# Retention with the v-products at the front of tiles 3 to 7, transposes of tiles 4 and 5 ahead of qk of tile 2, z's statistics one tile later, and the first tokens split in pairs

## The chip, the cores and the metric

The kernel runs on one core of a Trainium2 chip. The metric is the device time of one execution in microseconds (us). A core has five engines that run their own instruction streams and meet at semaphores: PE (TensorE, matrix products and transposes), DVE (VectorE), ACT (ScalarE), POOL (GpSimd) and SP (SyncE, which here only issues DMA transfers). PE writes to PSUM, a memory of 8 banks of 512 float32 columns in 128 partitions; DVE and ACT read it from there.

## The reference

A macaron block on x of shape (2, 512, 256), that is 1024 tokens of 256 features. Constants, reshapes and the drawing of inputs are left out.

```
...
x = x + 0.5 * ffn(layernorm(x))          # moe0
x = x + attn(layernorm(x))               # retention and mlp
x = x + 0.5 * ffn(layernorm(x))          # moe1

def attn(x):
    h = rms(x, retn_norm_w)
    q, k, v, g = h @ q_w, h @ k_w * scaling, h @ v_w, h @ g_w
    qr, kr = theta_shift(q, sin, cos), theta_shift(k, sin, cos)     # 16 heads of 16
    qk = einsum('bhsd,bhtd->bhst', qr, kr) * mask                   # causal, decaying
    qk = qk / clip(abs(sum(qk, -1)), 1.0, None)
    o = rms(einsum('bhst,bhtd->bhsd', qk, v))
    x = x + (silu(g) * o) @ out_w
    h = rms(x, final_norm_w)
    return x + gelu(h @ fc1_w + fc1_b) @ fc2_w + fc2_b

def ffn(h):                              # 2 shared and 16 routed experts, top 8
    comb = top8_weights(sigmoid(h @ gate_w.T))
    return shared(h) + einsum('eth,te->th', (silu(h @ Wg) * (h @ Wu)) @ Wd, comb)
```

## The kernel before

The 1024 tokens are 8 tiles of 128 (T = 8), in two halves of 4 tiles (TH = 4), which are the two sequences. Every float32 product of the big matrices is made as three products of rounded parts (`three`, lines 500 to 508): high by high, low by high and high by low. A high part is a copy that ACT rounds to float32r; the low part is the difference, taken by DVE (tokens, hidden values) or POOL (weights).

The order of the work is written out by hand: each engine has one function per stage, and these call small helpers that wait on semaphores and issue a few instructions. An engine does its instructions strictly in that order, so one that waits holds up everything behind it on that engine.

**The start.** DVE takes statistics of tiles 0 to 3 and normalises them into y. PE transposes each tile as it comes (`transpose_first_tokens`, lines 514 to 524), with products of zeros (`zeros`, line 510) as filler between and behind. ACT rounds the transposed half, 512 columns at a time (`head_of_tokens`, L988), DVE takes the rest (`rest_of_tokens`, L1315), and PE makes the router's logits (`logits`, lines 680 to 690) and then the first expert's product (`gate_up`). DVE goes on to statistics and normalisation of tiles 4 to 7, and PE transposes those (L534) after the first expert product.

**moe0 and moe1** are loops over experts: PE makes gate and up products (512 columns) and down products (256 columns), ACT and DVE make the hidden values, SP loads weights two experts ahead.

**Retention** is a loop over tiles s = 1 to 7 on every engine (PE lines 928 to 964, DVE lines 1596 to 1640). For tile s, PE transposes the rotated heads of q and k (`heads_transposed`, L828), makes the tile's product of keys and values (`state_product`, L860; not for tiles 3 and 7, the last of a sequence), projects the output of tile s - 3 (`out_project`), makes q and k of tile s + 1 (`project` "qk"), the scores of tile s (`scores`, L844), the products of masked scores and values of tile s - 1 (`own_transposed`, L875, called v-products here), v and g of tile s + 1 (`project` "vg"), the numerators of tile s - 1 (`numerators`, L885 and L891) and the transposes of the gated output of tile s - 2 (`out_transposed`, L902). The v-products and the state product share PSUM bank 2.

DVE does for tile s: the low part of the transposed output of tile s - 3 (`rest_of_output`, L1543), the squares' sums of tile s - 2 (`under_root`, L1583 to L1586), masking and adding of the state (`keep_state` L1566, `add_state` L1575), the output of tile s - 3 (`add_output`, L1549), the rotation of q and k of tile s + 1 (`rotate`, L1536 and L1537), four masks of scores (`mask_scores`, L1555) and the scaling of heads of tile s - 2 (`scale_heads`, L1592), which waits for a power that POOL takes (`inverse_rms`, L1793). ACT moves results out of PSUM (`keep_v`, `keep_heads`, `keep_own`, `squares`, `head_of_output`). After tile 5's masks DVE takes statistics of three tiles of z, the output of the block.

Two transposes of pairs stand in between (`transpose_pair`, L544): normalised tiles 4 and 5 in tile 1, behind qk of tile 2, and tiles 6 and 7 in tile 2, ahead of qk of tile 3.

**The mlp** (lines 757 to 790) begins while the last tiles of retention are still being finished: `up(0)`, `out_project(5)`, `up(1)`, `numerators(7)` and so on.

## Time and profile before

| what | value |
|---|---|
| median of 3 runs | 449.6 us (449.58 to 450.15) |
| the profiled execution's own time | 449.7 us |
| its span, first to last instruction | 447.8 us |
| PE busy | 439.4 us, 98% of the span |
| DVE busy | 283.3 us, 63% |
| ACT busy | 210.3 us, 47% |
| POOL busy | 175.6 us, 39% |
| granted TensorE clock, mean | 1.000 of full speed |

The span is what the trace covers, and 1.9 us of the execution lie outside it. A share of busy time is an average over stages: PE is busy in nearly every slice, and its waits lie in few places. Ends of matrix products are modelled, so starts are the surer times.

### The profile page before, as it was taken

How to read it: one execution, taken by the hardware profiler on the slowest of the kernel's cores; microseconds unless marked ns; L12 is line 12 of the kernel's file. 1: busy time of each engine (PE TensorE's matmuls, PEld its weight loads, DVE VectorE, ACT ScalarE, POOL GpSimd, SP SyncE). 2: the span in 40 equal slices, each digit the busy share in tenths (PEclk: the TensorE clock that was granted, in tenths of full speed). 3: DMA queues.
4: the chain of work that ended last, by engine and by line, in shares of the span. 5: the costliest groups of instructions: out<-in, count | busy, mean ns of one | idle time of the engine just before them, and what ended most of it. 6: DMA issues, size and time to landing. Idle time of an engine off the chain costs nothing.

```text
span 447.8 us, 8531 instructions
## 1 busy us (share of the span) xinstructions
PE 439.4 (98%) x2818; PEld 372.2 (83%) x2818; DVE 283.3 (63%) x536; ACT 210.3 (47%) x391; POOL 175.6 (39%) x173
## 2 busy tenths in 40 slices
PE   8999999999999999999999999999999999999997
PEld 3788888888888897777777997978888888888886
DVE  5756755555555489967977686584555555554546
ACT  4773444343354333454376667764443443433431
POOL 5325522122124135587779765550222212212210
PEclk9999999999999999999999999999999999999999
DMA  8425343344735020000002233340434234334302
GB/s 264 119 52 164 110 129 101 98 121 163 232 118 123 31 70 3 1 1 1 2 1 70 75 100 98 113 118 3 137 101 126 98 91 133 95 98 132 98 20 95
DMA packets 46667, 41.49 MB, mean 93 GB/s; under 512 B 4320, under 2 KB 37360, under 8 KB 46640
## 3 DMA queue, kind: packets, MB, share of 16 engines
q1 hardware_dynamic: 46336, 40.92, 30.4%
q8 instruction: 16, 0.26, 0.2%
q10 hardware_dynamic: 304, 0.21, 0.2%
q14 instruction: 11, 0.09, 0.1%
HBM read 39.94 MB, written 1.18 MB: 92 GB/s over the span
## 4 chain that ended last, share of the span: by engine, by line
PE 89%; DVE 6%; POOL 2%; issue 1%; ACT 1%; DMA 1%; POOLq 0%; DVEq 0%; ACTq 0%
PE ps L502 27%; PE ps L504 26%; PE ps L506 26%; PE ps L844 2%; PE ps L875 2%; DVE y L1302 2%; PE ps L534 1%; DVE stats L1292 1%; DMA x<-in_x 1%; PE ps L885 1%; PE ps L828 1%; POOL f L1793 1%; POOL rstd L1690 1%; PE ps L891 1%; PE ps L860 0%
## 5 line engine op out<-in xcount | busy, mean ns | idle before, releaser
L502 PE MATMUL ps<-yT_hi,gu_hi 128*128 128x512 f32 (+1 forms) x292 | 115.7, 396 | 0.1
L506 PE MATMUL ps<-yT_lo,gu_hi 128*128 128x512 f32 (+1 forms) x292 | 114.8, 393 | 0.0
L504 PE MATMUL ps<-yT_hi,gu_lo 128*128 128x512 f32 (+1 forms) x292 | 114.8, 393 | 0.0
L1408 DVE TENSOR_TENSOR hT_lo<-hid,hT_hi 128x512 fp32r<-128x512 f32 x71 | 64.6, 910 | 68.6 <-ACT hT_hi L1106 63.0
L502 PE MATMUL ps<-d_hi,hT_hi 128*128 128x256 f32 x320 | 91.0, 284 | 0.0
L504 PE MATMUL ps<-d_hi,hT_lo 128*128 128x256 f32 x320 | 90.5, 283 | 0.0
L506 PE MATMUL ps<-d_lo,hT_hi 128*128 128x256 f32 x320 | 90.4, 283 | 0.0
L1714 POOL TENSOR_TENSOR d_lo<-raw_d,d_hi 128x256 fp32r<-128x256 f32 x48 | 38.8, 809 | 114.0 <-ACT d_hi L1017 114.0
L1706 POOL TENSOR_TENSOR gu_lo<-raw_gu,gu_hi 128x512 fp32r<-128x512 f32 x32 | 42.0, 1314 | 88.5 <-ACT gu_hi L1011 86.6
L1391 DVE TENSOR_TENSOR sw<-sg,bc 128x512 f32<-128x512 f32 x63 | 45.7, 725 | 44.7 <-ACT sg L1076 44.7
L1076 ACT ACTIVATE sg<-ps 128x512 f32<-128x512 f32 x71 | 42.3, 596 | 56.4 <-PE ps L506 55.6
L506 PEld LDWEIGHTS ps<-yT_lo,gu_hi 128*128 128x128 f32 x292 | 55.1, 189 | 12.5
L504 PEld LDWEIGHTS ps<-d_hi,hT_lo 128*128 128x128 f32 x320 | 61.1, 191 | 3.1
L502 PEld LDWEIGHTS ps<-d_hi,hT_hi 128*128 128x128 f32 x320 | 60.8, 190 | 3.2
L502 PEld LDWEIGHTS ps<-yT_hi,gu_hi 128*128 128x128 f32 x292 | 55.3, 189 | 9.8 <-issue 0.3
L504 PEld LDWEIGHTS ps<-yT_hi,gu_lo 128*128 128x128 f32 x292 | 55.4, 190 | 9.2
L506 PEld LDWEIGHTS ps<-d_lo,hT_hi 128*128 128x128 f32 x320 | 61.1, 191 | 0.0
L1106 ACT ACTIVATE hT_hi<-hid 128x512 fp32r<-128x512 f32 x62 | 38.8, 626 | 22.2 <-DVE hid L1395 21.3
L1395 DVE TENSOR_TENSOR hid<-sw,ps 128x512 f32<-128x512 f32 x63 | 43.3, 687 | 5.8 <-PE ps L506 0.6
L1017 ACT ACTIVATE d_hi<-raw_d 128x256 fp32r<-128x256 f32 x48 | 20.0, 416 | 55.6 <-PE ps L506 55.3
L1011 ACT ACTIVATE gu_hi<-raw_gu 128x512 fp32r<-128x512 f32 x32 | 20.1, 630 | 20.4 <-PE ps L506 20.4
L1793 POOL TENSOR_TENSOR f<-f_in,nhalf 128x16 f32<-128x16 f32 x8 | 23.4, 2919 | 8.0 <-DVE f_in L1586 8.0
(165 smaller groups left out, 608.1 us busy)
## 6 DMA issues: line engine op xcount, KB each, us to landing
bc<-comb_T SPq DMA_DIRECT2D x64, 256.0 KB, 3.5
raw_gu<-in_Wg SPq DMA_DIRECT2D x32, 128.0 KB, 3.0
raw_gu<-in_Wu SPq DMA_DIRECT2D x32, 128.0 KB, 2.9
raw_d<-in_Wd SPq DMA_DIRECT2D x32, 128.0 KB, 2.1
raw_gu<-in_fc_w SPq DMA_DIRECT2D x16, 128.0 KB, 2.2
raw_d<-in_fc_w SPq DMA_DIRECT2D x16, 128.0 KB, 2.2
x<-in_x SPq DMA_DIRECT2D x4, 256.0 KB, 3.6
cos_t<-in_cos_t SPq DMA_DIRECT2D x4, 256.0 KB, 4.0
```

The source lines that it names most:

```text
L502: nc.tensor.matmul(dst, w_hi, m_hi, start=start, stop=False, skip_group_check=True)
L504: nc.tensor.matmul(dst, w_lo, m_hi, start=False, stop=False, skip_group_check=True)
L506: last = nc.tensor.matmul(dst, w_hi, m_lo, start=False, stop=stop, skip_group_check=True)
L1011: nc.scalar.activation(gate_up_of(n, j)[0], raw_gu[:, j], ACT.Copy).then_inc(guhi_done, 1)
L1076: nc.scalar.activation(sg[:, j], ps[:, j, :], ACT.Silu).then_inc(act_done, 1)
L1106: nc.scalar.activation(hT_hi[:, j, hidden_slot(n, j, h, part)], hid[:, j], ACT.Copy).then_inc(hhi_done, 1)
L1391: nc.vector.tensor_tensor(sw[:, j], sg[:, j], bc[:, j, h, :], ALU.mult).then_inc(sw_done, 1)
L1395: nc.vector.tensor_tensor(hid[:, j], weighted[:, j], ps[:, 2 + j, :], ALU.mult).then_inc(hid_done, 1)
L1408: nc.vector.tensor_tensor(hT_lo[:, j, slot], hid[:, j], hT_hi[:, j, slot].bitcast(F32), ALU.subtract).then_inc(hlo_done, 1)
L1706: nc.gpsimd.tensor_tensor(lo.rearrange("p m c i -> p (m c i)"), raw_gu[:, j].rearrange("p m c i -> p (m c i)"), hi.rearrange("p m c i -> p ...
L1714: nc.gpsimd.tensor_tensor(lo, raw_d[:, j], hi.bitcast(F32), ALU.subtract).then_inc(dlo_done, 1)
L1793: nc.gpsimd.tensor_tensor(f[:], f_in[:], nhalf[:], ALU.pow).then_inc(f_done, 1)
```

## The change

It is a change of order in four places, without new arithmetic.

- **The start.** Tiles 0 and 1 are transposed into banks 4 and 5, tiles 2 and 3 into banks 6 and 7. ACT and DVE take them as two pairs of 256 columns (4 instructions of 256 in place of 2 of 512 on each), and the logits are made in two pieces of 256 columns (12 products in place of 6). Of the filler behind the transposes, 512 columns go. The gate's transposes move from bank 7 to bank 2.
- **Tile 1.** PE's transposes of tiles 4 and 5 go ahead of qk of tile 2.
- **Tiles 3 to 7.** PE's v-products of tile s - 1 go from behind the scores to the front, behind the heads' transposes and ahead of `out_project`; the state product goes behind qk. On DVE `keep_state` and `add_state` of tiles 4 to 6 go behind the four masks, and `scale_heads` ahead of them. The waits change with it: the v-products of tile t now wait for `keep_state` of tile t, the state product for `keep_own` of the tile before. The statistics of three tiles of z go from the end of tile 5 to tile 6, between `under_root` and `add_output`.
- **The mlp's begin.** PE does `out_project(5)` ahead of `up(0)`; DVE does `rest_of_output(5)` and `under_root(6)` ahead of `rest_of_tokens`.

```diff
@@ transpose_first_tokens
-                        last = nc.tensor.transpose(ps[:, ACC + k, t * P:(t + 1) * P], y[:, t, k * P:(k + 1) * P], ident[:])
-                        if t == TH - 1:
+                        last = nc.tensor.transpose(ps[:, ACC + KD * (t // 2) + k, t % 2 * P:(t % 2 + 1) * P],
+                                                   y[:, t, k * P:(k + 1) * P], ident[:])
+                        if t == 1:
+                            last.then_inc(first_yT, 1)
+                        elif t == TH - 1:
                             last.then_inc(yT_done, 1)
-                zeros(2 * D, D)
+                zeros(D)
...
+            def first_logits():
+
+                pe.wait_ge(glo_done, 1)
+                for piece in range(2):
+                    cols = slice(2 * P * piece, 2 * P * (piece + 1))
+                    for k in range(KD):
+                        if piece == 0:
+                            pe.wait_ge(first_ylo, k + 1)
+                        else:
+                            pe.wait_ge(ylo_done, k + 1)
+                        last = three(ps[0:E, ACC, cols], gT_hi[:, k, :], gT_lo[:, k, :], yT_hi[:, k, cols], yT_lo[:, k, cols],
+                                     k == 0 and piece == 0, k == KD - 1)
+                last.then_inc(logits_done, 1)
...
             def mlp():
+                out_project(T - 3)
                 up(0)
-                out_project(T - 3)
                 up(1)
...
@@ state_product
-                if t > 1:
+                if t >= 3:
+
+                    pe.wait_ge(oT_done, t)
+                elif t > 1:
                     pe.wait_ge(oT_done, t - 1)
@@ own_transposed
-                if t + 1 < T and (t + 1) % NCH < NCH - 1:
+                if t < 2:
                     pe.wait_ge(st_mul, states(t + 1) + 1)
-                elif t > 0:
+                elif t % NCH < NCH - 1:
+                    pe.wait_ge(st_mul, states(t) + 1)
+                if t > 0:
                     pe.wait_ge(oT_done, t)
@@ retention, tensor
                     heads_transposed(s)
-                    if s == NCH + 2:
-                        out_transposed(s - 3)
-                    state_product(s)
                     if s == T - 1:
                         last_tile(s)
                         break
-                    if s == 2:
-                        transpose_pair(6, 1, yT_done)
-                    if s >= 3:
+                    if s == NCH + 2:
+                        out_transposed(s - 3)
+                    if s < 3:
+                        state_product(s)
+                    else:
+                        own_transposed(s - 1)
                         out_project(s - 3)
-                    project(s + 1, "qk")
                     if s == 1:
                         transpose_pair(4, 3, pair_T)
+                    elif s == 2:
+                        transpose_pair(6, 1, yT_done)
+                    project(s + 1, "qk")
+                    if s >= 3:
+                        state_product(s)
                     scores(s)
-                    own_transposed(s - 1)
+                    if s < 3:
+                        own_transposed(s - 1)
                     project(s + 1, "vg")
...
+            def first_head_of_tokens():
+                for piece in range(2):
+                    cols = slice(2 * P * piece, 2 * P * (piece + 1))
+                    for k in range(KD):
+                        if piece == 0:
+                            act.wait_ge(first_yT, k + 1)
+                        else:
+                            act.wait_ge(yT_done, k + 1)
+                        nc.scalar.activation(yT_hi[:, k, cols], ps[:, ACC + KD * piece + k, 0:2 * P],
+                                             ACT.Copy).then_inc(yhi_done if piece else first_yhi, 1)
...
+            def first_rest_of_tokens(piece):
+                cols = slice(2 * P * piece, 2 * P * (piece + 1))
+                for k in range(KD):
+                    if piece == 0:
+                        dve.wait_ge(first_yhi, k + 1)
+                    else:
+                        dve.wait_ge(yhi_done, k + 1)
+                    nc.vector.tensor_tensor(yT_lo[:, k, cols], ps[:, ACC + KD * piece + k, 0:2 * P], yT_hi[:, k, cols].bitcast(F32),
+                                            ALU.subtract).then_inc(ylo_done if piece else first_ylo, 1)
...
@@ mlp, vector
+                rest_of_output(T - 3)
+                under_root(T - 2)
                 rest_of_tokens(2, 0, final_w, (0, ACC))
-                under_root(T - 2)
-                rest_of_output(T - 3)
                 add_output(T - 3)
@@ retention, vector
                     if 2 <= s < T - 1:
                         under_root(s - 2)
-                    if s % NCH < NCH - 1:
+                    if s == T - 2:
+                        statistics(2, z, range(TH - 1), added)
+                    if s < 3:
                         keep_state(s)
                         add_state(s)
...
-                    elif s == 2:
-                        scale_heads(0)
+                    if 2 <= s < T - 1:
+                        scale_heads(s - 2)
                     mask_scores(s, 0)
-                    if s < T - 1:
-                        mask_scores(s, 1)
-                    if s >= 3:
+                    if s == T - 1:
                         scale_heads(s - 2)
-                    if s == T - 1:
-                        mask_scores(s, 1)
+                    mask_scores(s, 1)
                     mask_scores(s, 2)
                     mask_scores(s, 3)
-                    if s == T - 3:
-                        statistics(2, z, range(TH - 1), added)
+                    if s > 3 and s % NCH < NCH - 1:
+                        keep_state(s)
+                        add_state(s)
```

Three places show how the instructions move. The first is PE at the start, from the second pair's transposes to the first expert product, before:

```order
L521 MATMUL ps<-ident,y 128x128 x4
L512 MATMUL ps<-cos_t 128x512
L512 MATMUL ps<-cos_t 128x256
L502 MATMUL ps<-yT_hi,gT_hi 16x512
L504 MATMUL ps<-yT_hi,gT_lo 16x512
L506 MATMUL ps<-yT_lo,gT_hi 16x512
```

and in the change (its lines are numbered otherwise: L504, L506 and L508 are the three products, L514 the filler, L523 the transposes; of the four groups of three logits the first two stand here):

```order
L523 MATMUL ps<-ident,y 128x128 x4
L514 MATMUL ps<-cos_t 128x256
L504 MATMUL ps<-yT_hi,gT_hi 16x256
L506 MATMUL ps<-yT_hi,gT_lo 16x256
L508 MATMUL ps<-yT_lo,gT_hi 16x256
L504 MATMUL ps<-yT_hi,gT_hi 16x256
L506 MATMUL ps<-yT_hi,gT_lo 16x256
L508 MATMUL ps<-yT_lo,gT_hi 16x256
```

A filler of 512 columns has gone, and the logits have half the columns and twice the number.

The second place is PE in tile 4, from the heads' transposes (L828) to the output's projection, with the semaphores waited for, before:

```order
L828 MATMUL ps<-ident,qkp 128x128 [waits qkp_done]
L828 MATMUL ps<-ident,qkp 128x128 x3
L860 MATMUL ps<-v,qkp 128x136 [waits oT_done,v_kept]
L860 MATMUL ps<-v,qkp 128x136
L502 MATMUL ps<-o_hi,aT_hi 128x256 [waits alo_done]
```

and in the change (L847 the heads' transposes, L899 the v-products):

```order
L847 MATMUL ps<-ident,qkp 128x128 [waits qkp_done]
L847 MATMUL ps<-ident,qkp 128x128 x3
L899 MATMUL ps<-att,v 32x128 [waits att_done,oT_done]
L899 MATMUL ps<-att,v 32x128 x3
L899 MATMUL ps<-att,v 32x128 [waits att_done]
L899 MATMUL ps<-att,v 32x128 x3
L899 MATMUL ps<-att,v 32x128 [waits att_done]
L899 MATMUL ps<-att,v 32x128 x3
L899 MATMUL ps<-att,v 32x128 [waits att_done]
L899 MATMUL ps<-att,v 32x128 x3
L504 MATMUL ps<-o_hi,aT_hi 128x256 [waits alo_done]
```

The sixteen v-products of tile 3 now stand between the heads' transposes and the output's projection; the state product comes later, behind qk.

The third place is DVE from the rotation in tile 5 to that in tile 6, before:

```order
L1537 TENSOR_TENSOR rot_s<-ps,sin_t 128x512
L1555 TENSOR_TENSOR att<-ps,causal 128x512 [waits av_done,score_done] x2
L1592 TENSOR_TENSOR o_n<-ps,f 128x256 [waits og_done,f_done]
L1555 TENSOR_TENSOR att<-ps,causal 128x512 [waits av_done,score_done] x2
L1292 BN_STATS stats<-z 128x6 [waits z_done] x3
L1295 BN_AGGR mv<-stats 128x2 [waits stats_done] x3
L1543 TENSOR_TENSOR aT_lo<-ps,aT_hi 128x256 [waits ahi_done]
L1583 TENSOR_REDUCE ssq<-sq 128x16 [waits f_done,sq_done]
L1584 TENSOR_SCALAR den<-sq 128x16
L1586 SCALAR_TENSOR_TENSOR f_in<-ssq,den 128x16 [waits post]
L1566 TENSOR_TENSOR st_new<-ps,blocks 128x272 [waits st_done,av_done,state_done]
L1575 TENSOR_TENSOR st<-st,st_new 128x272 [waits st_mul]
```

and in the change:

```order
L1588 TENSOR_TENSOR rot_s<-ps,sin_t 128x512
L1643 TENSOR_TENSOR o_n<-ps,f 128x256 [waits og_done,f_done]
L1606 TENSOR_TENSOR att<-ps,causal 128x512 [waits av_done,score_done] x4
L1617 TENSOR_TENSOR st_new<-ps,blocks 128x272 [waits st_done,av_done,state_done]
L1626 TENSOR_TENSOR st<-st,st_new 128x272 [waits st_mul]
L1594 TENSOR_TENSOR aT_lo<-ps,aT_hi 128x256 [waits ahi_done]
L1634 TENSOR_REDUCE ssq<-sq 128x16 [waits f_done,sq_done]
L1635 TENSOR_SCALAR den<-sq 128x16
L1637 SCALAR_TENSOR_TENSOR f_in<-ssq,den 128x16 [waits post]
L1332 BN_STATS stats<-z 128x6 [waits z_done] x3
L1335 BN_AGGR mv<-stats 128x2 [waits stats_done] x3
```

The state of the tile comes directly behind the masks, the scaling of heads ahead of them, and the statistics of z have passed the output's low part and the squares' sums.

## Rows read from the trace of the kernel before

**Rows 1.** The page: granted clock by slices, and the chain that ended last
```profile
PEclk9999999999999999999999999999999999999999
...
PE 89%; DVE 6%; POOL 2%; issue 1%; ACT 1%; DMA 1%; POOLq 0%; DVEq 0%; ACTq 0%
```

**Rows 2.** What PE waited for: total us, times, longest
```profile
PE ps L502 <- DVE aT_lo L1543: 1.0, 2, 0.5
```

**Rows 3.** Timeline of the start: start, length (us), engine, line, work, [idle before, releaser]
```profile
6.82 1.15 ACT L1011 ACTIVATE gu_hi<-raw_gu 128x512 fp32r<-128x512 f32 x2
...
8.53 1.46 PE L512 MATMUL ps<-cos_t 128*128 128x512 f32 x4
8.62 1.08 ACT L988 ACTIVATE yT_hi<-ps 128x512 fp32r<-128x512 f32 x2 [0.65 <-PE ps L521]
...
9.25 1.29 DVE L1315 TENSOR_TENSOR yT_lo<-ps,yT_hi 128x512 fp32r<-128x512 f32 x2 [0.95 <-ACT yT_hi L988]
...
11.47 0.40 PE L502 MATMUL ps<-yT_hi,gu_hi 128*128 128x512 f32 x1
...
13.67 1.79 DVE L1302 TENSOR_SCALAR y<-x,mv,rstd 128x256 f32<-128x256 f32 x4 [1.54 <-POOL rstd L1690]
...
14.32 0.41 PE L696 MATMUL ps<-ident,probT 16*128 16x16 f32 x4
...
15.52 0.77 PE L534 MATMUL ps<-ident,y 128*128 128x128 f32 x5 [0.30 <-DVE y L1302]
```

**Rows 4.** Timeline of tiles 1 and 2: instructions of 256 columns on ACT and DVE
```profile
180.49 0.84 ACT L995 ACTIVATE yT_hi<-ps,retn_w 128x256 fp32r<-128x256 f32 x2 [1.24 <-PE ps L544]
...
181.97 0.87 DVE L1325 SCALAR_TENSOR_TENSOR yT_lo<-ps,retn_w,yT_hi 128x256 fp32r<-128x256 f32 x2
```

**Rows 5.** Timeline of tile 1 around the pair's transposes, PE and DVE
```profile
177.56 2.47 DVE L1555 TENSOR_TENSOR att<-ps,causal 128x512 f32<-128x512 f32 x4
...
178.36 0.50 PE L502 MATMUL ps<-qk_hi,yT_hi 128*128 128x512 f32 x1 [0.22 <-ACT qkT L1221]
...
179.85 0.60 PE L544 MATMUL ps<-ident,y 128*128 128x128 f32 x4
180.38 1.15 PE L844 MATMUL ps<-bc,qkT 32*128 32x256 f32 x16
```

**Rows 6.** Timeline of tile 3: heads, low part of the output, its projection
```profile
192.20 0.60 PE L828 MATMUL ps<-ident,qkp 128*128 128x128 f32 x4
...
192.82 0.42 DVE L1543 TENSOR_TENSOR aT_lo<-ps,aT_hi 128x256 fp32r<-128x256 f32 x1 [0.71 <-ACT aT_hi L1243]
...
193.30 0.39 PE L502 MATMUL ps<-o_hi,aT_hi 128*128 128x256 f32 x1 [0.49 <-DVE aT_lo L1543]
```

**Rows 7.** Timeline of tiles 4 and 5: projections of output, rotation, state
```profile
201.49 0.38 PE L502 MATMUL ps<-o_hi,aT_hi 128*128 128x256 f32 x1
...
203.89 0.69 DVE L1536 TENSOR_TENSOR rot_c<-ps,cos_t 128x512 f32<-128x512 f32 x1 [0.81 <-PE ps L506]
...
209.67 0.38 PE L502 MATMUL ps<-o_hi,aT_hi 128*128 128x256 f32 x1
...
210.17 0.44 DVE L1566 TENSOR_TENSOR st_new<-ps,blocks 128x272 f32<-128x272 f32 x1
```

**Rows 8.** Timeline of tile 7: squares' sums on DVE, v-products on PE
```profile
225.28 0.42 DVE L1583 TENSOR_REDUCE ssq<-sq 128x16 f32<-128x256 f32 x1 [1.00 <-ACT sq L1250]
...
225.48 1.08 PE L875 MATMUL ps<-att,v 128*32 128x128 f32 x32
```

**Rows 9.** Timeline of the mlp's begin, PE, POOL and DVE
```profile
232.18 0.47 PE L502 MATMUL ps<-yT_hi,gu_hi 128*128 128x512 f32 x1
...
233.39 2.92 POOL L1793 TENSOR_TENSOR f<-f_in,nhalf 128x16 f32<-128x16 f32 x1 [1.79 <-DVE f_in L1586]
...
236.35 0.43 DVE L1592 TENSOR_TENSOR o_n<-ps,f 128x256 f32<-128x256 f32 x1 [0.33 <-POOL f L1793]
...
236.92 0.63 PE L885 MATMUL ps<-ident,oT 128*128 128x128 f32 x4 [0.85 <-DVE o_n L1592]
```

More of the change, by code:

```diff
@@ L971, in _ @@
             for k in range(KD):
-                last = nc.tensor.transpose(ps[:, 7, k * E:(k + 1) * E], gate[:, k * P:(k + 1) * P], ident[0:E, 0:E])
+                last = nc.tensor.transpose(ps[:, 2, k * E:(k + 1) * E], gate[:, k * P:(k + 1) * P], ident[0:E, 0:E])
             last.then_inc(gT_done, 1)
@@ L1276, in _ @@
             act.wait_ge(gT_done, 1)
-            nc.scalar.activation(gT_hi[:], ps[:, 7, 0:KD * E].rearrange("p (k e) -> p k e", e=E), ACT.Copy).then_inc(ghi_done, 1)
+            nc.scalar.activation(gT_hi[:], ps[:, 2, 0:KD * E].rearrange("p (k e) -> p k e", e=E), ACT.Copy).then_inc(ghi_done, 1)
             for j in range(2):
@@ L1449, in moe @@
                 if m == 0:
-                    rest_of_tokens(3 * m, 0)
+                    first_rest_of_tokens(0)
+                    first_rest_of_tokens(1)
                     statistics(3 * m, x, of_half(1), ready)
```

7 lines of the change are left out of this document (4 added, 3 removed).

## The prediction

> **What bounds the kernel now.** I read the page first: the chain that ended last is 89% PE, and the clock granted to PE is at its full level in all 40 slices [rows 1]. So the kernel is a row of PE instructions, and a change of order that adds none can gain only what PE waits for. The list of PE's waits comes next. Apart from the very start, where it waits for the input, it has few entries: the two longest together are the low part of the transposed output, two waits of 1.0 us in sum, the longer 0.5 [rows 2], so the other is about 0.5 too. The timelines then show where each wait lies and who was late: at the start PE waits for the router's tokens and again, 0.30 us, for the last normalised tile [rows 3]; in tile 1 it waits 0.22 for ACT's copy of the heads [rows 5]; in tile 3 the low part lands at 193.24, and the projection that needs it starts at 193.30 after 0.49 of idling [rows 6]; and at the mlp's begin the numerators of tile 7 wait 0.85 for DVE's scaling, which waited for POOL's power [rows 9]. Everything else on PE follows without a gap, so what PE gains early is carried to the end unless a later wait takes it back.
>
> **The change part by part.** Times are of the profiled execution, 449.7 us by its own clock; the median of the runs shown is 449.6, so a gain found in the one is taken off the other as it stands.
>
> *The start.* Before, ACT's first 512 columns begin at 8.62, when the last pair is transposed, and DVE's two low parts run from 9.25 to 10.54; the first expert product starts at 11.47 [rows 3]. In the change the first pair waits only for ACT, which rounds weights until 6.82 + 1.15 = 7.97 [rows 3]. A piece of 256 columns costs ACT 0.84 / 2 = 0.42 and DVE 0.87 / 2 = 0.43 [rows 4]. ACT has its first piece at 8.39, its second pair from 8.81, done at 9.65; DVE runs from 8.4 without a gap for 4 x 0.43 = 1.74 and ends at 10.14, 0.4 earlier than now. Those rows are of instructions that also scale by a weight; the plain subtraction of 256 columns that the change uses takes 0.42 alone [rows 6], and two plain ones of 512 take 1.29 [rows 3], so half of that, 0.65 a pair of pieces, is the floor: 8.4 + 1.29 = 9.69, 0.85 earlier. The rows thus put the price of splitting between 0 and 0.45 us on DVE. The Trainium skill (VectorE: DVE Perf Modes, section on the TRN2 errata) speaks against the split: each instruction pays a fixed 120 cycles from PSUM at 0.96 GHz whatever its width, which as an estimate is 0.25 us for two more instructions. By that rule the end would be 9.94, 0.6 earlier; by the rows' upper price 0.4. I take 0.5. PE's first expert product then comes about 1 us earlier, but that is not what PE keeps: the last normalised tile of the second half, at 13.67 + 1.79 = 15.46, gates the transposes that restart at 15.52 [rows 3], and its chain (statistics, POOL's root, normalising) begins behind DVE's low parts. It moves by DVE's 0.5, and PE waits there for the rest. **-0.5 us**, ends -0.2 and -1.0.
>
> *The pair in tile 1.* The transposes fill PE while ACT copies the heads, so the 0.22 wait [rows 5] is covered, and the scores follow qk without the 0.53 between 179.85 and 180.38. But the scores also need the four masks of tile 0, which end at 177.56 + 2.47 = 180.03 [rows 5]. They start at about 180.08 in place of 180.38: **-0.3**, and that is also the most; the other end is 0.
>
> *Tile 3.* The heads' transposes start at 192.20 and take some 0.5 [rows 6, 5]; the v-products now follow and take 1.08 at most [rows 8], to about 193.75. The low part is there at 193.24, so the projection does not wait. Before, projection started at 193.30 and the v-products' 1.05 came later; now 193.75 includes them. Gain 1.05 - 0.45 = **-0.6**, the 0.49 of the row and a handover; the other end is -0.3, if masks of the tile before arrive late.
>
> *Tiles 4 and 5* have no wait now, and gain nothing.
>
> *Tile 6.* The second 0.5 [rows 2] goes likewise, since the statistics of z no longer stand ahead of the low part on DVE. But the v-products of tile 5 now wait for that tile's `keep_state`, behind the masks; I put this at 0.2 (the sum of the ring is below, in the rival). **-0.3**, ends -0.5 and 0.
>
> *Tile 7.* Here the change makes a wait. DVE idled 1.00 us before 225.28 [rows 8], so it had finished tile 6 at 224.28. Now z's statistics, `keep_state` and `add_state`, two of 0.44 [rows 7], lie in this tile's run. PE comes 1.2 earlier by the terms above, so its own v-products, before over at 225.48 + 1.08, end near 225.4 [rows 8]. DVE finishes the masks perhaps 0.4 earlier, at 223.9, adds 0.88 for the state, 0.42 and two small instructions that I put at 0.3 for the squares' sums, and 0.42 for the low part [rows 7, 8, 6]: 225.9. **+0.5**, ends 0 and +0.9. What is queued behind the waiting projection is the last tile's scores.
>
> *The mlp's begin.* The projection goes ahead of `up(0)`, which before started at 232.18 [rows 9], and on DVE the squares' sums go ahead of the tokens' two low parts, 1.29 [rows 3], together with the output's low part, 0.42 [rows 6]. So POOL's power of 2.92 us, which started at 233.39, comes 0.9 earlier in relation to DVE's other work, and the numerators at 236.92 lose nearly all of their 0.85 and of the handover, about 1.0 together [rows 9]. `up(0)` pays for it: its tokens now come later on DVE, and the projection ahead of it covers only a part; I put what is left at 0.3. Net **-0.7**, ends -1.0 and -0.2.
>
> POOL's and ACT's order is unchanged but for the start, SP's altogether: no transfer is moved, added or passed. The gate's change of bank costs nothing, since its readers are long done. Sum: -0.5 - 0.3 - 0.6 - 0.3 + 0.5 - 0.7 = -1.9, so 449.7 - 1.9 = **447.8 us**, and by the median 447.7; I give 447.8.
>
> **Rivals.** About 0.2%, 0.9 us, is what a measurement here can tell from no change.
>
> - *The forecast*, 447 to 448.3: 0.50.
> - *The start gives nothing*, because tiles 4 to 7 are held by something other than DVE's order (the root on POOL stands behind a weight of the second expert there). Then -1.4: 448.3. For it: PE's wait is on exactly these tiles [rows 3]. Against: the 1.54 of DVE's idling before 13.67 was for POOL's root, which itself waited for statistics. 0.15.
> - *More falls through*: tile 7 does not wait, the start gives 0.9. Then -2.9: 446.8. 0.13.
> - *Waits change places*: tile 6 gains nothing, tile 7 loses 0.9, the mlp's begin gains 0.2 and the start 0.3. That is -0.3 - 0.3 - 0.6 + 0.9 - 0.2 = -0.5: 449.2. 0.12.
> - *The ring of a tile becomes the bound*: slower. Before, the v-products of a tile were half a tile behind the state. Now each waits for DVE's last instruction of the tile before: v-products 1.05, projection to rotation 203.89 - 201.49 = 2.40, rotation 2 x 0.69, scaling 0.43, four masks 2.47, `keep_state` 0.44 [rows 5, 7, 9]. End to end that is 8.2 us, and a PE tile is 209.67 - 201.49 = 8.18 [rows 7]. For it: the two are equal on paper. Against: DVE's instructions overlap, four masks in 2.47 are 0.6 each and not 0.69, so the ring is nearer to 7.8. It is paid in four tiles, 4 to 7; against a gain of 1.9 it decides from 0.5 us a tile, and is slower by over 0.2% from 0.7. At 0.8, which takes a power of POOL that lands behind the rotation: 447.8 + 3.2 = 451.0. 0.07.
> - *The clock falls at the start*, as filler goes. Rows show 2.4 GHz throughout [rows 1], after PE's idling at the start too. If it fell to 1.2 GHz, the first expert product, 11.47 to 14.32 [rows 3], would take twice its 2.85; PE has about 0.5 more of waiting to hide it in, so +2.3: 450.1, less than 0.2% from before. 0.03. The Trainium skill (TensorE: Matmul & The Clock Gate, Part 1) says that the clock is gated to half when the array has been idle and released by activity; no stretch of this trace shows the lower level.
>
> **How the numbers follow.** Faster by over 0.2% is the first three, 0.78; within 0.2% the fourth and the last, 0.15; slower the ring, 0.07. The range leaves out the ring, the clock and the outer edge of the third and fourth cases, together under 0.2: 446.8 to 449.2.
>
> **What would show it.** In the changed profile the list of PE's waits should lose the low part in tile 3 and the qkT wait in tile 1; DVE's last low part at the start should end near 10.0, the last y near 14.95, with PE waiting about 1 us there; tile 7 should show a new wait for the low part of some 0.5; the numerators of tile 7 should wait under 0.2. From tile 3 on, PE should be 1.4 ahead of its old times, and 1.9 from the mlp on. The prediction is wrong if the v-products wait on `keep_state` in every tile of the ring, or if the y of tiles 4 to 7 do not move.

## The result, and the profile after

The changed kernel takes 447.95 us (median of 6 runs, 447.49 to 448.38) against 449.59 (449.45 to 450.37) before: a ratio of 0.9957, 95% interval 0.9947 to 0.9967. The profiled execution took 447.77, its span 445.8. The forecast was 447.8.

Since PE runs with few gaps, the start of the same instruction in both traces tells at each point how far the new kernel is ahead. Between kernels of the same order such starts repeat to about 0.05 us, apart from the very start. There every kernel has PE make the same filler products of 512 columns, from 2.46 on, and five of them take a different time in each trace (before, after, and with the start alone):

```profile
2.46 4.01 PE L512 MATMUL ps<-cos_t 128*128 128x512 f32 x5
```
```profile
2.46 3.67 PE L514 MATMUL ps<-cos_t 128*128 128x512 f32 x5
```
```profile
2.46 4.47 PE L514 MATMUL ps<-cos_t 128*128 128x512 f32 x5
```

They follow one another at 0.85 us while the clock is at 1.2 GHz, and at 0.43 once it is at 2.4 GHz. The trace records the rise at 5.87 before, at 5.20 after, and between 4.42 and 7.64 in the experiments, behind the same filler each time; why it comes at different times is not known.

The gate's transposes stand behind the filler and start at 6.40 before, 6.07 after and 5.68 to 6.87 in the experiments, though the gate's weights have landed by 4.4 in every trace. In the new order ACT and DVE come to the first tokens right behind the gate. Among the thirteen traces with the new start, the first product behind the transposes of tiles 4 to 7 comes at 15.20 to 15.40 where the gate's transposes start by 6.57, and at 15.48 to 15.77 where they start at 6.69 to 6.87, and all that follows moves along. So up to 0.5 us of the start's gain below is missing in an execution whose clock rises late. In the old order ACT idled 0.65 before its first tokens [rows 3], which would hide such a delay; its one trace does not test that.

Where experiments are compared, the difference at the heads of tile 1 is taken off first, and the text then says "in relation to the heads".

| point on PE | before | after | ahead | step, predicted | step, measured |
|---|---|---|---|---|---|
| first transposes | 6.86 | 6.79 | 0.07 | | (input) |
| first expert product | 11.47 | 10.28 | 1.19 | | |
| first product behind the transposes of tiles 4 to 7 | 16.04 | 15.24 | 0.80 | start -0.5 | -0.73 |
| scores of tile 1 | 180.38 | 179.40 | 0.98 | tile 1 -0.3 | -0.18 |
| numerators of tile 2 | 199.19 | 197.64 | 1.55 | tile 3 -0.6 | -0.57 |
| numerators of tile 4 | 215.56 | 213.86 | 1.70 | tiles 4, 5: 0 | -0.15 |
| numerators of tile 5 | 223.75 | 221.68 | 2.07 | tile 6 -0.3 | -0.37 |
| scores of tile 7 | 227.40 | 225.57 | 1.83 | tile 7 +0.5 | +0.24 |
| numerators of tile 7 | 236.92 | 234.51 | 2.41 | mlp's begin -0.7 | -0.58 |
| transposes of tile 7's output | 244.72 | 242.12 | 2.60 | none | -0.19 |
| first product of the second half | 255.10 | 253.09 | 2.01 | none | **+0.59** |
| last product | 444.18 | 442.16 | 2.02 | sum -1.9 | -1.95 and the input's 0.07 |

The page of the kernel after: clock and chain, which answer to [rows 1].

```profile
PEclk9999999999999999999999999999999999999999
...
PE 81%; DVE 8%; POOL 4%; issue 3%; ACT 2%; DMA 1%; DVEq 0%; ACTq 0%; POOLq 0%; SPq 0%
```

What PE waits for in the kernel after (us in total, times, longest), where [rows 2] had 1.0 for the low part:

```profile
PE ps L539 <- DVE y L1342: 0.8, 2, 0.4
PE ps L539 <- DVE y L1345: 0.5, 1, 0.5
...
PE ps L504 <- DVE yT_lo L1357: 0.4, 1, 0.4
PE ps L504 <- DVE aT_lo L1594: 0.2, 1, 0.2
...
PE ps L863 <- DVE att L1606: 0.2, 1, 0.2
```

The two waits of tiles 3 and 6 have gone, and so has the copy of the heads in tile 1. In their place stand short ones, and one that nobody forecast: 0.5 for `y` of line 1345, the normalised output of the second half.

The start, timeline of the kernel after, for [rows 3]:

```profile
7.53 0.65 ACT L1147 ACTIVATE yT_hi<-ps 128x256 fp32r<-128x256 f32 x2
8.16 1.57 DVE L1367 TENSOR_TENSOR yT_lo<-ps,yT_hi 128x256 fp32r<-128x256 f32 x4
...
10.28 0.39 PE L504 MATMUL ps<-yT_hi,gu_hi 128*128 128x512 f32 x1
...
12.87 1.79 DVE L1342 TENSOR_SCALAR y<-x,mv,rstd 128x256 f32<-128x256 f32 x4 [1.54 <-POOL rstd L1741]
...
14.39 1.09 PE L539 MATMUL ps<-ident,y 128*128 128x128 f32 x6 [0.40 <-DVE y L1342]
15.24 0.48 PE L504 MATMUL ps<-yT_hi,gu_hi 128*128 128x512 f32 x1
```

DVE's low parts end at 9.73 in place of 10.54, and `y` comes 0.80 earlier, which is what PE keeps of the 1.19 that it had.

Tiles 1, 3, 4, 6 and 7, for [rows 5 to 8]:

```profile
179.40 1.15 PE L863 MATMUL ps<-bc,qkT 32*128 32x256 f32 x16 [0.17 <-DVE att L1606]
...
191.84 0.42 DVE L1594 TENSOR_TENSOR aT_lo<-ps,aT_hi 128x256 fp32r<-128x256 f32 x1 [0.70 <-ACT aT_hi L1283]
192.77 0.38 PE L504 MATMUL ps<-o_hi,aT_hi 128*128 128x256 f32 x1
...
199.49 0.42 DVE L1594 TENSOR_TENSOR aT_lo<-ps,aT_hi 128x256 fp32r<-128x256 f32 x1 [0.31 <-ACT aT_hi L1283]
200.41 0.38 PE L504 MATMUL ps<-o_hi,aT_hi 128*128 128x256 f32 x1
...
214.85 0.43 DVE L1617 TENSOR_TENSOR st_new<-ps,blocks 128x272 f32<-128x272 f32 x1
215.33 1.08 PE L899 MATMUL ps<-att,v 128*32 128x128 f32 x32
...
223.22 0.44 DVE L1626 TENSOR_TENSOR st<-st,st_new 128x272 f32<-128x272 f32 x1
224.20 0.42 DVE L1594 TENSOR_TENSOR aT_lo<-ps,aT_hi 128x256 fp32r<-128x256 f32 x1
224.67 0.39 PE L504 MATMUL ps<-o_hi,aT_hi 128*128 128x256 f32 x1 [0.18 <-DVE aT_lo L1594]
```

In tiles 3 and 4 the low part is done 0.5 us ahead of its projection. In tile 6 the v-products start 0.05 behind the end of `keep_state` (215.28): the ring of the tile closes there, once. In tile 7 the projection starts 0.05 behind the low part.

The mlp from its begin to the second half, POOL, DVE and PE, for [rows 9]:

```profile
230.91 2.92 POOL L1844 TENSOR_TENSOR f<-f_in,nhalf 128x16 f32<-128x16 f32 x1 [1.12 <-DVE f_in L1637]
231.63 0.47 PE L504 MATMUL ps<-yT_hi,gu_hi 128*128 128x512 f32 x1 [0.39 <-DVE yT_lo L1357]
234.51 0.60 PE L909 MATMUL ps<-ident,oT 128*128 128x128 f32 x4
236.51 1.67 POOL L1829 TENSOR_SCALAR z<-x,mv,rstd 128x256 f32<-128x256 f32 x1
238.16 2.92 POOL L1844 TENSOR_TENSOR f<-f_in,nhalf 128x16 f32<-128x16 f32 x1
...
245.42 0.88 POOL L1733 TENSOR_TENSOR rms<-pw,nhalf 128x3 f32<-128x3 f32 x1
246.33 1.84 DVE L1345 TENSOR_SCALAR y<-z,rms 128x256 f32<-128x256 f32 x3 [2.79 <-POOL rms L1733]
248.70 0.41 DVE L1600 TENSOR_TENSOR z<-ps,z 128x256 f32<-128x256 f32 x1
...
251.71 0.81 DVE L1345 TENSOR_SCALAR y<-z,rms 128x256 f32<-128x256 f32 x1 [1.34 <-POOL rms L1733]
252.57 0.76 PE L539 MATMUL ps<-ident,y 128*128 128x128 f32 x5 [0.49 <-DVE y L1345]
253.09 0.48 PE L504 MATMUL ps<-yT_hi,gu_hi 128*128 128x512 f32 x1
```

The numerators at 234.51 no longer wait. But PE, 2.60 ahead at 242.12, then meets a row that is only 1.98 ahead: the last `y` starts at 251.71 where it started at 253.69. PE waits 0.49 for it, and from there on the lead is 2.0 to the end.

### The profile page after: what moved, and what is told of

The parts are those of the page before. It is cut to its first block, busy times and chain, and to the rows that moved or that the text cites. A ratio compares the mean times of both kernels' runs of the same rounds, so it can differ in the third digit from the quotient of the medians.

```text
span 445.8 us, 8543 instructions
## 1 busy us (share of the span) xinstructions
PE 438.1 (98%) x2822; PEld 372.9 (84%) x2822; DVE 282.6 (63%) x538; ACT 209.7 (47%) x393; POOL 176.8 (40%) x173
## 4 chain that ended last, share of the span: by engine, by line
PE 81%; DVE 8%; POOL 4%; issue 3%; ACT 2%; DMA 1%; DVEq 0%; ACTq 0%; POOLq 0%; SPq 0%
PE ps L504 25%; PE ps L508 25%; PE ps L506 25%; DVE y L1342 2%; DVE att L1606 2%; PE ps L863 1%; PE ps L899 1%; PE ps L539 1%; DVE stats L1332 1%; POOL gu_lo L1753 1%; DMA x<-in_x 1%; POOL d_lo L1765 1%; POOL f L1844 1%; POOL rstd L1741 1%; PE ps L909 0%
## 5 line engine op out<-in xcount | busy, mean ns | idle before, releaser
L504 PE MATMUL ps<-yT_hi,gu_hi 128*128 128x512 f32 (+1 forms) x292 | 115.7, 396 | 0.4 <-DVE yT_lo L1357 0.4
L508 PE MATMUL ps<-yT_lo,gu_hi 128*128 128x512 f32 (+1 forms) x292 | 114.8, 393 | 0.0
L506 PE MATMUL ps<-yT_hi,gu_lo 128*128 128x512 f32 (+1 forms) x292 | 114.7, 393 | 0.0
L504 PE MATMUL ps<-d_hi,hT_hi 128*128 128x256 f32 x320 | 90.9, 284 | 0.0
L506 PE MATMUL ps<-d_hi,hT_lo 128*128 128x256 f32 x320 | 90.5, 283 | 0.0
L508 PE MATMUL ps<-d_lo,hT_hi 128*128 128x256 f32 x320 | 90.4, 283 | 0.0
L1765 POOL TENSOR_TENSOR d_lo<-raw_d,d_hi 128x256 fp32r<-128x256 f32 x48 | 39.7, 828 | 113.9 <-ACT d_hi L1046 113.9
L508 PEld LDWEIGHTS ps<-yT_lo,gu_hi 128*128 128x128 f32 x292 | 55.1, 189 | 12.5
L504 PEld LDWEIGHTS ps<-yT_hi,gu_hi 128*128 128x128 f32 x292 | 55.3, 189 | 10.0 <-issue 0.6
L506 PEld LDWEIGHTS ps<-d_hi,hT_lo 128*128 128x128 f32 x320 | 61.1, 191 | 3.0
L504 PEld LDWEIGHTS ps<-d_hi,hT_hi 128*128 128x128 f32 x320 | 60.8, 190 | 3.2
L506 PEld LDWEIGHTS ps<-yT_hi,gu_lo 128*128 128x128 f32 x292 | 55.3, 189 | 9.1
L508 PEld LDWEIGHTS ps<-d_lo,hT_hi 128*128 128x128 f32 x320 | 61.1, 191 | 0.0
```

The lines of the kernel that those rows point to most:

```text
L504: nc.tensor.matmul(dst, w_hi, m_hi, start=start, stop=False, skip_group_check=True)
L506: nc.tensor.matmul(dst, w_lo, m_hi, start=False, stop=False, skip_group_check=True)
L508: last = nc.tensor.matmul(dst, w_hi, m_lo, start=False, stop=stop, skip_group_check=True)
L1765: nc.gpsimd.tensor_tensor(lo, raw_d[:, j], hi.bitcast(F32), ALU.subtract).then_inc(dlo_done, 1)
```

## The experiments

Theory A: the gain is the sum of the waits that the change takes off PE, at the start as far as DVE's row to `y` moves; and part of it is given back at the transposes of tiles 4 to 7 in the mlp, where POOL and DVE are late. "The changed kernel" is at 447.95 in all of them. Medians within one another's spread are not told apart; the matched starts are.

**The start alone**, on the kernel before: the hunks of `transpose_first_tokens`, `first_logits`, `first_head_of_tokens`, `first_rest_of_tokens` and the gate's bank, nothing else.

> The kernel before with the change of the start alone (pairs of 256 columns, one filler of 512 columns less). Theory A (what is kept is what DVE's chain to the last normalised tile gains; PE waits for the rest there): first expert product near 10.3 in place of 11.47, the transposes of tiles 4 to 7 restart near 15.25 in place of 15.52 after a wait of about 0.4, heads of tile 1 about 0.75 us earlier, end about 0.7 earlier: 448.9. Rival 1 (the filler and the earlier logits count in full): 1.2 earlier, 448.4, without a wait at the transposes. Rival 2 (a later wait of the old order, the low part in tile 3 or DVE's scaling at the mlp's begin, takes it back): heads of tile 1 earlier by 0.75, but the end by less than 0.2.

449.16 (448.7 to 449.96), before 449.91 beside it, ratio 0.9977 (0.9963 to 0.9992). In this profile PE's first transposes came 0.25 later, because the clock rose only at 6.93; x landed no later. Counted from the first transposes, the first expert product is 1.00 earlier, the transposes restart after a wait of 0.40, and the product behind them is 0.62 earlier; the heads of tile 1 are 0.60 earlier and the last product 0.55. Without that allowance the four are 0.75, 0.37, 0.35 and 0.30. Either way PE keeps only a part of what it wins (rival 1 falls), and the old order takes next to nothing of that back (rival 2 falls).

**One filler back.**

```diff
-                zeros(D)
+                zeros(2 * D, D)
```

> The changed kernel with the filler of 512 zero columns behind the start's transposes put back (one instruction of PE, some 0.6 us by the spacing of the others, 3.67 for five of them at 2.46). Theory A (DVE's chain to the normalised tiles 4 to 7 sets the end of the start): logits and the first expert product come up to 0.6 later, the two waits of 0.4 at the transposes of tiles 4 to 7 shrink by as much, and the first product behind them comes at 15.25 to 15.35 as now, the end within 0.1 of 447.95. Rival (the filler's columns are what the start gained): everything 0.6 later, 448.5.

447.62 (447.41 to 448.0). The timeline of this kernel:

```profile
8.44 1.42 DVE L1367 TENSOR_TENSOR yT_lo<-ps,yT_hi 128x256 fp32r<-128x256 f32 x4 [0.17 <-ACT yT_hi L1147]
...
11.19 0.39 PE L504 MATMUL ps<-yT_hi,gu_hi 128*128 128x512 f32 x1
...
12.99 1.39 DVE L1342 TENSOR_SCALAR y<-x,mv,rstd 128x256 f32<-128x256 f32 x4 [1.54 <-POOL rstd L1741]
...
14.38 1.09 PE L539 MATMUL ps<-ident,y 128*128 128x128 f32 x8
15.23 0.48 PE L504 MATMUL ps<-yT_hi,gu_hi 128*128 128x512 f32 x1
```

The first expert product comes 0.91 later, and the product behind the transposes at 15.23 in place of 15.24. The filler's removal gained nothing; what the start gained is DVE's. With the filler PE arrives just as the tiles are ready, and the wait is gone without a gain.

**The pair behind qk again**, in tile 1.

```diff
-                    if s == 1:
-                        transpose_pair(4, 3, pair_T)
-                    elif s == 2:
+                    if s == 2:
                         transpose_pair(6, 1, yT_done)
                     project(s + 1, "qk")
+                    if s == 1:
+                        transpose_pair(4, 3, pair_T)
```

> The changed kernel with the transposes of tiles 4 and 5 behind qk of tile 2, as before. Theory A: the wait of 0.22 for ACT's copy of the heads returns and the 0.17 ahead of the scores (DVE's masks) goes, so that scores of tile 1 come 0.2 later in relation to the heads (3.37 between them in place of 3.18) and all that follows too: 448.15. Rival (masks of the tile before gate the scores in either order): no difference at the scores, 447.95.

447.88 (447.81 to 448.41), which does not resolve 0.2. The rows do: 3.36 from the heads to the scores in place of 3.18, the wait of 0.22 for ACT's copy is back, and the 0.2 stays at every point up to 290 us (0.25 more is lost near 295, as in other runs; see the mlp's begin). Tile 1 is worth 0.18, and the new wait of 0.17 for DVE's masks, in the row of the scores above, is why it isn't more.

**State product behind the scores**, in tiles 4 to 6.

```diff
-                    if s >= 3:
-                        state_product(s)
                     scores(s)
+                    if s >= 3:
+                        state_product(s)
```

> The changed kernel with PE's state product of tiles 4 to 6 behind the scores in place of ahead of them. Tiles 4 and 5 gained 0.08 and 0.09 each that no wait accounts for. Theory A (PE's handover from qk to the scores costs about 0.1, and from qk to the state product nothing): 0.1 more in each of tiles 4, 5 and 6, scores of a tile 0.45 earlier behind qk, numerators 0.1 later; end 0.25 to 0.3 later: 448.2. Rival (the gain comes from elsewhere in the tile): no difference, 447.95. Second rival (the state is then late for DVE and the v-products of the next tile wait for it): more than 0.3 a tile, over 449.

447.78 (447.55 to 448.25). Scores come 0.45 earlier, numerators of each tile where they were (within 0.02): theory A's handover falls. What tiles 4 and 5 gained has another reason, which a row of the kernel before shows:

```profile
201.01 0.42 DVE L1543 TENSOR_TENSOR aT_lo<-ps,aT_hi 128x256 fp32r<-128x256 f32 x1 [1.30 <-ACT aT_hi L1243]
```

It ends at 201.43, and the projection of tile 4 started at 201.49 [rows 7], 0.06 behind, exactly as in tile 3, where the low part ended at 193.24 and the projection started at 193.30 [rows 6]. So PE waited for the low part in tile 4 as well (and in tile 5: 209.62 and 209.67), by too little to be listed. The length of the step agrees: the four state products ahead of the projection took 0.66 there, and where nothing is waited for behind them they take 0.55 to 0.57 (from 184.87 to 185.44 before, from 202.62 to 203.17 after). This is read from the rows; no run took this wait alone away.

**Statistics of z back in tile 5**, on DVE behind the state.

```diff
-                    if s == T - 2:
-                        statistics(2, z, range(TH - 1), added)
...
                     if s > 3 and s % NCH < NCH - 1:
                         keep_state(s)
                         add_state(s)
+                    if s == T - 3:
+                        statistics(2, z, range(TH - 1), added)
```

> The changed kernel with the statistics of three tiles of z back at the end of tile 5's row on DVE (behind the state, ahead of the output's low part of tile 3). Theory A (the low part gates the projection in tile 6): the low part comes 1.29 later, the projection waits and starts about 1.05 later in relation to the heads of tile 6; the wait of 0.18 for the low part in tile 7 goes, since DVE has the statistics behind it; the rest is carried: end 0.6 to 0.9 later, 448.55 to 448.85. Rival (the state's order alone, the v-products' wait for it, is what tile 6 hangs on): the statistics cost nothing, 447.95.

448.88 (448.45 to 449.5), the low part ahead of the projection of tile 3's output again:

```profile
217.55 0.38 PE L504 MATMUL ps<-o_hi,aT_hi 128*128 128x256 f32 x1 [0.91 <-DVE aT_lo L1594]
```

0.99 lost in tile 6, 0.09 of it back in tile 7, 0.9 at the end in relation to the heads. The low part gates tile 6, so the rival falls. Theory A expected 0.2 back in tile 7; only half came, since there the low part stands behind the state on DVE wherever the statistics are.

**Tile 7, two ways.** The state of tile 6 is added later on DVE:

```diff
                         keep_state(s)
-                        add_state(s)
+                        if s < T - 2:
+                            add_state(s)
...
                         add_output(s - 3)
+                    if s == T - 1:
+                        add_state(s - 1)
```

> The changed kernel with the adding of tile 6's state on DVE (0.44 us at 223.22, needed first by the numerators of tile 7) behind the adding of the output of tile 4, where DVE idles 0.63 before tile 7's masks. Theory A (in tile 7 the output's low part ends 0.05 ahead of its projection, so DVE's row sets it, and the state's two instructions ahead of it are the cost that the change made there): the low part ends 0.36 earlier at 224.26, the projection starts 0.25 earlier, directly behind the v-products (224.42 in place of 224.67), and the tile 5 power 0.36 earlier, so that nothing takes it back before the mlp's begin; there up to(0)'s wait for the tokens' low part or the last y may take some back: numerators of tile 7 0.1 to 0.25 earlier, end 447.7 to 447.95. Rival (ACT's or PE's chain sets the low part): no difference at the projection.

447.63 (447.45 to 448.25). The projection starts directly behind the v-products, 0.23 earlier in relation to the heads, and so do the numerators of tile 7 (0.23) and the end (0.18). The other way puts the low part ahead of the squares' sums:

```diff
-                    if s == T - 1:
-                        under_root(s - 2)
                     if s >= 3:
                         rest_of_output(s - 3)
-                    if 2 <= s < T - 1:
+                    if s >= 2:
                         under_root(s - 2)
```

> The changed kernel with the output's low part in tile 7 ahead of the squares' sums on DVE, as in the other tiles. Theory A: the projection starts 0.25 earlier (224.42), but the power of tile 5 on POOL, which DVE's scaling waits for (it ended at 227.26, scaling at 227.34), starts 0.35 to 0.4 later, so the numerators of tile 6 come 0.2 later than in the changed kernel in place of 0.25 earlier, and the end 0.1 to 0.2 later: 448.1. Rival (only the projection's wait counts): 0.25 earlier at the numerators of tile 6, end up to 0.25 earlier.

448.47 (447.98 to 448.86). The projection is 0.22 earlier as well, but the numerators of tile 6 are 0.28 later, and the end 0.26:

```profile
228.23 0.42 DVE L1643 TENSOR_TENSOR o_n<-ps,f 128x256 f32<-128x256 f32 x1 [0.48 <-POOL f L1842]
...
228.80 0.41 PE L909 MATMUL ps<-ident,oT 128*128 128x128 f32 x2 [0.34 <-DVE o_n L1643]
```

Same place, same 0.25 of wait removed, and opposite ends: the second way delays the input of POOL's power of 2.9 us, for which DVE's scaling and then PE wait.

**The mlp's begin in the old order.**

```diff
-                out_project(T - 3)
                 up(0)
+                out_project(T - 3)
...
-                rest_of_output(T - 3)
-                under_root(T - 2)
                 rest_of_tokens(2, 0, final_w, (0, ACC))
+                under_root(T - 2)
+                rest_of_output(T - 3)
```

> The changed kernel with the mlp's begin in the old order on PE (tokens' first product ahead of the projection) and DVE (tokens' low parts ahead of the output's). Theory A (the reorder gains 0.6 at the numerators of tile 7, but POOL's queue behind the power of tile 7 sets the last y, so that most of it is given back at the transposes of tiles 4 to 7): numerators of tile 7 about 0.6 later than in the changed kernel, wait there about 0.6 to 0.8; last y only about 0.2 later, wait at the transposes down from 0.49 to about 0.1; end only 0.1 to 0.25 later: 448.1. Rival (what PE gains early is carried to the end): 0.6 later at the end, 448.5, with the 0.49 still at the transposes.

448.13 (447.74 to 448.82). Timeline of PE and DVE:

```profile
235.17 0.62 PE L909 MATMUL ps<-ident,oT 128*128 128x128 f32 x4 [0.86 <-DVE o_n L1643]
...
251.92 0.83 DVE L1345 TENSOR_SCALAR y<-z,rms 128x256 f32<-128x256 f32 x1 [1.34 <-POOL rms L1733]
252.42 1.15 PE L539 MATMUL ps<-ident,y 128*128 128x128 f32 x8
```

In relation to the heads the numerators of tile 7 are 0.57 later, the last `y` 0.12, and the first product of the second half 0.15. So of the 0.57 that the mlp's reorder gains, 0.42 is given back at the `y`. (At the last product the difference is 0.34. The other 0.19 is lost near 295, at the last part's transposes of tiles 4 to 7, where no kernel here changes anything; 0.1 to 0.35 goes there in half of the runs. In every trace the product behind those transposes starts 0.57 or 0.58 behind the end of DVE's last `y` there, so PE waits for DVE. DVE begins these four 1.47 to 1.52 behind the start of POOL's root where nothing is lost, and 1.59 to 1.80 where something is. What delays it then was not tried.)

**What holds the last y.** Two ways to have it earlier. POOL's residual of tile 7 moves from ahead of the power of tile 7 into retention's last tile:

```diff
                     if u == 1:
-                        residual_base(T - 1)
                         inverse_rms(T - 1)
...
                         residual_base(s - 1)
+                        residual_base(s)
```

> The changed kernel with POOL's normalised residual of tile 7 (1.67 us at 236.51) moved from ahead of the power of tile 7 to retention's last tile, behind the residual of tile 6, where POOL idles 1.12 us. Theory A (POOL's queue sets the last y): the power of tile 7 starts with DVE's f_in at about 237.8 in place of 238.16, everything behind it on POOL and the last y come 0.3 to 0.4 earlier, the wait at the transposes of tiles 4 to 7 falls from 0.49 to about 0.15, end 447.6; the power of tile 6 may start up to 0.5 later, which costs 0.1 to 0.3 at the numerators of tile 7 if it does. Rival (DVE's or PE's own chain sets the last y): the wait stays 0.49 and the end where it is, 447.95.

447.55 (447.29 to 447.89). Its power starts at 237.84, the last `y` 0.3 earlier, and the first product of the second half 0.32 earlier in relation to the heads; PE too comes there about 0.2 earlier, so the wait falls only to 0.4, not to 0.15. The other way is DVE's order:

```diff
-                normalise(2, range(TH, T - 1), z, rms, False)
                 hidden_rest(4)
                 add_output(T - 1)
                 statistics(2, z, [T - 1], added)
+                normalise(2, range(TH, T - 1), z, rms, False)
                 hidden_rest(5)
```

> The changed kernel with three instructions of DVE in the mlp reordered: adding of the output of tile 7 and its statistics go ahead of the normalising of tiles 4 to 6, so they no longer wait for POOL's root of tiles 4 to 6 (DVE idles 2.79 us there). Theory A: statistics of tile 7 end near 247.2 in place of 249.8, POOL's root of tile 7 follows its two low parts, the last y comes near 250.3 in place of 252.5, the wait of 0.49 at the transposes of tiles 4 to 7 goes, and the end comes 0.5 earlier: 447.45. Rival 1 (a later wait takes it back: the 0.41 at the transposes of the next stage grows to 0.9): 447.95. Rival 2 (the hidden values' low parts come too late behind the statistics and PE waits for them in a down product): slower than 447.95.

447.16 (446.91 to 447.68), ratio to before 0.993 (0.9903 to 0.9957). Timeline of DVE and PE:

```profile
246.66 0.43 DVE L1332 BATCH_NORM_STATS2 stats<-z 128x6 f32<-128x256 f32 x1
...
247.22 1.24 DVE L1345 TENSOR_SCALAR y<-z,rms 128x256 f32<-128x256 f32 x3
...
249.74 0.83 DVE L1345 TENSOR_SCALAR y<-z,rms 128x256 f32<-128x256 f32 x1
...
251.66 1.04 PE L539 MATMUL ps<-ident,y 128*128 128x128 f32 x8
252.45 0.47 PE L504 MATMUL ps<-yT_hi,gu_hi 128*128 128x512 f32 x1
```

The statistics of tile 7 end at 247.31 in place of 249.79, the last `y` starts 2 us earlier, the wait is gone, and the second half starts 0.75 earlier in relation to the heads, carried to the end (0.74). The give-back was a matter of order on DVE: the statistics of tile 7, ready since PE's projection ended near 246.2, stood behind a normalising that waited 2.79 for POOL.

**Together.** Both of these, and then with the later adding of the state as well.

> The changed kernel with the statistics of tile 7 ahead of the normalising of tiles 4 to 6 on DVE (as in the earlier run of it) and also POOL's residual of tile 7 in retention's last tile. Theory A: with the last y no longer late, the second edit is worth only what it gave PE ahead of the transposes, 0.15 to 0.2 at the transposes of tile 7's output: 0.65 + 0.2 = 0.85 ahead of the changed kernel, 447.0. Rival (the two gains are the same one): nothing more than the first edit alone, 447.2.

447.07 (446.84 to 447.66): 0.87 ahead of the changed kernel at the second half, in relation to the heads.

> The three edits together: state of tile 6 added later, statistics of tile 7 ahead of the normalising, POOL's residual of tile 7 early. Theory A (each removes another wait of PE, and none is behind another): 0.85 + 0.1 to 0.25, 446.8 to 446.95. Rival (the wait at the mlp's first product, 0.39, and the transposes of the next stage take the new one back): 447.0.

446.84 (446.55 to 447.4), ratio to before 0.9931 (0.9919 to 0.9944): 1.07 ahead at the second half, of which the last product keeps 0.86; again about 0.2 goes near 295. It is the fastest of the kernels here, 2.9 below the 449.72 measured beside it.

## Why the prediction came out, step by step

- **The start** was sized too low: -0.73 against -0.5, within its ends. The mechanism held: PE keeps what DVE's row gains (the runs with the start alone and with the filler). The prices were off: without a gap the four pieces take DVE 1.42 (with the filler back), not 1.74, and ACT's two pairs took 0.65 and 0.66, not 0.84; the rows that the forecast took [rows 4] also scale by a weight. The 1.57 of the changed kernel holds 0.15 of waiting for ACT's second pair. The Trainium skill (VectorE: DVE Perf Modes, the TRN2 errata) prices an instruction from PSUM at a fixed 120 cycles and its columns at 0.96 GHz; two instructions more are 0.25 us as an estimate, and the trace shows about half of it: 1.42 against 1.29 [rows 3] is 0.13 more. DVE also began at 8.16, not 8.4, and that was luck: the clock rose early. With the filler back the gate's transposes started at 6.57, near the 6.40 of the kernel before, and DVE at 8.44, as forecast. PE's wait there was foretold at about 1 us and is 0.40 in the list.
- **Tile 1** gained 0.18, not 0.3: with the start's lead taken off, the scores began at 180.20, not at the 180.08 that the masks' end gave. The new wait of 0.17 is for the masks, as said.
- **Tile 3** gained 0.57 as forecast.
- **"Tiles 4 and 5 have no wait now, and gain nothing"** is the step that failed: 0.15 together. The low part ended 0.05 ahead of the projection there too, and that gap was never compared since the list of waits did not name it.
- **Tile 6**: the wait for the low part went and the v-products' wait for the state came, 0.26 (0.51 from the output's transposes to them, where 0.24 is usual). -0.37 against -0.3.
- **Tile 7**: the wait came for the reason given, DVE's state ahead of the low part, but was half as long. DVE's masks ended at 222.84, not 223.9: they follow PE, whose lead was put at 1.2 there, though the terms before it came to 1.7, and was 2.07. (The statistics of z, which the forecast also counts to this run of DVE, stand ahead of tile 6's masks; its sum left them out.)
- **The mlp's begin**: -0.58 against -0.7 up to the numerators of tile 7, the new wait for the tokens at 0.39 against 0.3. But the step stopped there. "What PE gains early is carried to the end unless a later wait takes it back" was never followed to the last `y`, and that took 0.59. Another 0.19 was won ahead of the transposes of tile 7's output, and is missing when the mlp's begin is undone. These transposes start 0.05 behind the end of DVE's gating `o_g` in all three kernels (244.67, 242.07, and 242.90 with the begin undone), and that instruction took 0.93 before, 0.92 with the begin undone and 0.50 after. In the two long ones a subtraction of POOL started 0.1 us ahead of it. This is read from the rows; no run changed it alone.

```profile
243.74 0.93 DVE L1475 TENSOR_TENSOR o_g<-o_n,sgate 128x256 f32<-128x256 f32 x1
```
```profile
241.57 0.50 DVE L1526 TENSOR_TENSOR o_g<-o_n,sgate 128x256 f32<-128x256 f32 x1
```

- **The ring** closed in one tile only, by 0.26, so that rival fell.
- **The clock** was misread. The forecast has 2.4 GHz throughout and no stretch at the lower level, but the filler at the start ran at 1.2 GHz in the kernel before too, until 5.87. The profile's clock row shows full speed there because its first entry is the rise. From the rise to the last product the clock stayed full, with one filler less as well, so this rival fell too.

The total was nearly exact because errors cancelled, which is luck. The steps that came out better than forecast (start 0.23, tiles 4 and 5 0.15, tile 6 0.07, tile 7 0.26, the output of tile 7 0.19) sum to 0.90; the unforeseen 0.59 and the steps that came out smaller (0.12, 0.03 and 0.12) sum to 0.86.

## What to carry to other kernels

When an edit makes PE run earlier, follow its new lead through every later place where another engine's row joins, and ask whether that row moves by as much; here POOL's and DVE's moved 2.0 where PE had moved 2.6. A start that lies 0.05 behind its operand's end is likely a wait, listed or not. When an edit takes the slack out of a start, ask what then stands at its head; here it is the moment at which the clock rises. And among two orders that remove the same wait, take the one that delays no input of the slowest instruction (here POOL's power, 2.9 us).

## What was not expected of the hardware

One of four equal instructions of DVE took twice its time when POOL worked beside it. This is the kernel after, the group of the first `y` by tile (duration min, median and max in ns), and POOL's timeline there:

```profile
L1342 DVE TENSOR_SCALAR y<-x,mv,rstd x4: 402/412/820, 12.9 to 14.3; 128x256 f32<-128x256 f32 x4
```

```profile
13.41 0.78 POOL L1765 TENSOR_TENSOR d_lo<-raw_d,d_hi 128x256 fp32r<-128x256 f32 x1 [0.58 <-ACT d_hi L1046]
```

The long one, the third, started at 13.52, after POOL's subtraction, and ended at 14.34, 0.15 behind it. With the filler back, POOL's subtraction started at 14.27, and the same four took 1.39 in place of 1.79. The longest case stands in the last part, with 3.76 to 3.78 in every trace here (this row is of the kernel after):

```profile
290.97 3.77 DVE L1342 TENSOR_SCALAR y<-x,mv,rstd 128x256 f32<-128x256 f32 x4
```

Three of these four took 1.40, 0.82 and 1.38. Each started behind one of three subtractions of POOL in a row and ended 0.15 behind the end of it. PE's product behind the transposes waits for the last of them: it starts 1.02 to 1.22 behind the first transpose there, where 0.85 is enough at the start with the filler back. So PE loses 0.2 to 0.4 there, in the kernel before too; no run moved POOL's work away. The Trainium skill (SBUF — State Buffer, two separate sides) says that DVE and GpSimd share a pair of ports as an exclusive lock, so that the one that comes second is blocked for the whole instruction; the 0.41 more of the third at the start are in keeping with that. POOL's residual shows the other side: 1.67 at 236.51, while DVE subtracted hidden values (two operands in that memory), and 1.23 for the one of the tile before.
